# A chunked recurrence with its four batches laid on four groups of 32 partitions

**Profiler page.** How to read it: one execution, slowest core, us unless ns; L and a number is a source line. 1 busy time by engine, 2 the same in 40 slices (tenths; PEclk the granted TensorE clock), 3 DMA queues, 4 the chain that set the end, 5 groups by cost and what they waited for, 6 DMA issues and landing times. The chain is left out here.

```text
span 3830.9 us, 163438 instructions
## 1 busy us (share of the span) xinstructions
PE 3537.2 (92%) x67844; PEld 2775.8 (72%) x68036; DVE 2782.1 (73%) x4539; ACT 2629.8 (69%) x4201; POOL 3005.9 (78%) x1778
## 2 busy tenths in 40 slices
PE   3699817999999999999999999999999999999994
PEld 1577615777777777777777777777777777777773
DVE  6565555677777777777777777777777777777775
ACT  4111123777777777777777777777777777777774
POOL 0222116899999999999999999999999999999991
PEclk8555558999999999999999999999999999999997
DMA  0000041111112111121111121111211111111111
GB/s 25 13 12 12 6 147 34 29 33 33 33 38 61 32 31 31 33 59 40 33 33 32 36 59 33 33 33 33 66 31 31 31 33 41 42 33 33 31 30 54
DMA packets 111075, 142.06 MB, mean 37 GB/s; under 512 B 47120, under 2 KB 55216, under 8 KB 109744
## 3 DMA queue, kind: packets, MB, share of 16 engines
q1 hardware_dynamic: 105312, 135.89, 14.1%
q10 hardware_dynamic: 5712, 5.49, 0.4%
HBM read 30.77 MB, written 4.19 MB: 9 GB/s over the span
## 5 line engine op out<-in xcount | busy, mean ns | idle before, releaser
L491 PE MATMUL R<-wqkv,xt 128*128 (+1 forms) x2304 | 1089.4, 596 | 12.2 <-POOL xt L781 6.6
L491 PEld LDWEIGHTS R<-wqkv,xt 128*128 128x128 f32 x2304 | 395.1, 191 | 295.3 <-issue 281.6
L795 POOL TENSOR_TENSOR rotated_k<-normed_k,scaled_tables 128x1024 f32<-128x1024 f32 x192 | 455.4, 2372 | 183.9 <-DVE normed_k L710 183.9
L792 POOL TENSOR_TENSOR rotated_q<-normed_q,scaled_tables 128x1024 f32<-128x1024 f32 x192 | 454.5, 2367 | 49.5 <-POOL scaled_tables L785 24.6
L799 POOL TENSOR_TENSOR rotated_q<-rotated_q,normed_q 128x1024 f32<-128x1024 f32 x192 | 453.5, 2362 | 15.1
L803 POOL TENSOR_TENSOR rotated_k<-rotated_k,normed_k 128x1024 f32<-128x1024 f32 x192 | 452.6, 2357 | 15.1
L801 POOL TENSOR_TENSOR normed_k<-normed_k,scaled_tables 128x1024 f32<-128x1024 f32 x192 | 454.4, 2367 | 0.0
L797 POOL TENSOR_TENSOR normed_q<-normed_q,scaled_tables 128x1024 f32<-128x1024 f32 x192 | 454.4, 2367 | 0.0
L538 PEld LDWEIGHTS b<-attn_out_t,wo 128*128 128x128 f32 x3072 | 372.9, 192 | 91.1 <-issue 91.1
L681 ACT ACTIVATE attn_out_t<-R 128x1024 f32<-128x1024 f32 x192 | 198.0, 1031 | 289.9 <-PE R L497 289.9
L538 PE MATMUL b<-attn_out_t,wo 128*128 128x128 f32 x3072 | 374.0, 275 | 0.5 <-issue 0.5
(11 more groups left out here) (273 smaller groups left out, 8003.3 us busy)
## 6 DMA issues: line engine op xcount, KB each, us to landing
values_ring<-values_raw SPq DMA_DIRECT2D x1536, 64.0 KB, 2.0
wqkv<-in_Wqkv SPq DMA_DIRECT2D x6, 1536.0 KB, 6.7
features<-big SPq DMA_DIRECT2D x64, 56.0 KB, 2.0
wo<-in_Wo SPq DMA_DIRECT2D x6, 512.0 KB, 3.7
keys_t<-in_zeros SPq DMA_DIRECT2D x5, 512.0 KB, 3.6
w<-in_W ACTq DMA_DIRECT2D x1, 2304.0 KB, 13.4
Y<-in_hidden SPq DMA_DIRECT2D x1, 2048.0 KB, 7.3
memory_res<-in_hidden SPq DMA_DIRECT2D x8, 256.0 KB, 2.9
```

The costliest lines, as they stand in the source:

```text
L491: mm = pe.matmul(region[:, 512 * h:512 * h + 512], x_tile[:, par, :], wf[:, bass.ds(o, 512)], start=True, stop=True)
L792: pool.tensor_tensor(Q4(rotated_q[:, :]), swapped(normed_q[:, :]), table(1), ALU.mult).then_inc(s["q_sin"], 1)
L795: pool.tensor_tensor(Q4(rotated_k[:, :]), swapped(normed_k[:, :]), table(3), ALU.mult).then_inc(s["k_sin"], 1)
```

**Timings so far.**

- median of 3 runs: 3834.74 us (3831.8 to 3840.65)
- the profiled execution: 3832.81 us, span 3830.9 us
- PE busy: 3537.2 us (92%)
- DVE / ACT / POOL busy: 2782.1 / 2629.8 / 3005.9 us
- mean granted TensorE clock: 0.923 of full speed
- TensorE clock between 100 and 550 us: 0.50
- PE busy from 200 to 250 us (in the chunks): 46.52 us of 50
- DVE, ACT and POOL busy in the same stretch: 28.82, 9.00 and 13.75 us

**Task.**

```python
def _mem_loss(p, k_t, v_t):
    W1 = p[:D * D].reshape(D, D)
    W2 = p[D * D:].reshape(D, D)
    pred = jax.nn.silu(k_t @ W1.T) @ W2.T
    return jnp.sum((pred - v_t) ** 2)
...
def step(carry, xs):
    Sm, Wm = carry
    gt, et, tt, at = xs
    Sm = et[:, None] * Sm - tt[:, None] * gt
    Wm = (1.0 - at[:, None]) * Wm + Sm
    return ((Sm, Wm), Wm)
outs = []
for c0 in range(0, S, CHUNK):
    sl = slice(c0, c0 + CHUNK)
    g = _grad_fn(W_state, k[:, sl], v[:, sl]) * GRAD_SCALE
    gn = jnp.maximum(jnp.linalg.norm(g, axis=-1, keepdims=True), EPS)
    g = g * jnp.minimum(MAX_GRAD_NORM / gn, 1.0)
    xs = (jnp.swapaxes(g, 0, 1), eta[:, sl].T, theta[:, sl].T, alpha[:, sl].T)
    (S_state, W_state), Wtraj = jax.lax.scan(step, (S_state, W_state), xs)
    ...
    h = jax.nn.silu(jnp.einsum('btd,btod->bto', q[:, sl], W1t))
    outs.append(jnp.einsum('bto,btpo->btp', h, W2t))
```

**Change tried.** All of the chunk code is rewritten so that batch b lies on partitions 32b to 32b + 31 where features are on partitions; where tokens are, batches 0 and 1 lie on partitions 0 to 63 and batches 2 and 3 on 64 to 127, two side by side. Each product of the four batches then uses different rows and columns of the TensorE array. The hidden and the prediction are each computed twice, in both layouts, in place of the transposes and copies of hidden and error, and the queries' hidden is made in the feature layout only. The per-batch DMA of features is gone (GpSimd stages six rows of all batches with one copy). The sigmoid, formerly clamp, exp, add and reciprocal, is one ScalarE activation from the sigmoid table, and the table is exchanged twice in each chunk for the norm's logarithm and exponential. The update is split, so that W1 is updated ahead of the rest. MT and E become 128 x 2048 instead of 64 x 4096, the value convolution is scaled by 0.2 in the gates, and the product with Wo in the output runs by batch. GpSimd now makes slope, squares and last_mix on 128 partitions (not shown). Hunks below leave out most waits, and most removed lines.

```diff
-        MT = sb("MT", [C, B, S])
-        E = sb("E", [C, B, S])
+        MT = sb("MT", [P, B // 2, S])
...
-                for b in range(B):
+                for g in range(B // 2):
                     for h in range(H2):
                         pe.wait_ge(s["m_ev"], n - 2)
-                        pe.matmul(banks[5 + n % 3][0:C, :], sel[:, b, :], sg[:, i, 512 * h:512 * h + 512],
-                                  start=True, stop=True).then_inc(s["m_mm"], 1)
+                        for half in range(2):
+                            mm = pe.matmul(banks[5 + n % 3][half * C:(half + 1) * C, :], sel[:, 2 * half + g, :],
+                                           sg[:, i, 512 * h:512 * h + 512], start=True, stop=True)
...
-                for b in range(B):
-                    sp.dma_start(features[:, 1 - par, b, :, :], big[b * D:(b + 1) * D, K_:EB + 1, bass.ds(n * C, C)]
-                                 ).then_inc(s["features_loaded%d" % (1 - par)], 16)
...
+                    wait(pe, "rows_staged", c)
+                    wait(pe, "w1_updated", c - 1, loop)
                     for b in range(B):
+                        mm = pe.matmul(FEATURE[rows(b), 0:C], state[rows(b), par, W1T, 0, :], staged[rows(b), par, K_, :],
+                                       start=True, stop=True)
+                    mm.then_inc(s["z_t_made"], 1)
+                    for b in range(B):
+                        mm = pe.matmul(at(TOK, b, 0, D), staged[rows(b), par, K_, :], state[rows(b), par, W1T, 0, :],
                                        start=True, stop=True)
                     mm.then_inc(s["z_made"], 1)
+                    settled(pe)
+                    wait(pe, "state_updated", c - 1, loop)
+                    for b in range(B):
+                        mm = pe.matmul(at(KQ, b, 0, C), staged[rows(b), par, K_, :], staged[rows(b), par, Q_, :],
+                                       start=True, stop=True)
+                    mm.then_inc(s["keys_by_queries"], 1)
+                if here(n, loop):
+                    wait(pe, "rows_staged", n)
+                    wait(pe, "tokens_in_sbuf", n - 1, loop)
+                    wait(pe, "query_hidden", R, loop)
+                    for i in range(3):
+                        for h in range(2):
+                            t = slice(h * C, (h + 1) * C)
+                            mm = pe.matmul(QUERY[t, P + i * GD:P + (i + 1) * GD], staged[t, 1 - par, i, :], ident[t, t], start=True, stop=True)
+                    mm.then_inc(s["tokens_transposed"], 1)
...
+                    wait(pe, "hidden_t_ready", c)
+                    for b in range(B):
+                        mm = pe.matmul(FEATURE[rows(b), C:2 * C], state[rows(b), par, W2T, 0, :], hidden_t[rows(b), par, :],
+                                       start=True, stop=True)
+                    mm.then_inc(s["prediction_t_made"], 1)
                     settled(pe)
                     wait(pe, "hidden_ready", c)
                     for b in range(B):
-                        mm = pe.transpose(pT[0:D, b * C:(b + 1) * C], hidden[:, par, b * D:(b + 1) * D], ident[0:C, 0:C])
-                    mm.then_inc(s["hidden_transposed"], 1)
-                    wait(pe, "hidden_t_in_sbuf", c)
+                        mm = pe.matmul(at(TOK, b, D, D), hidden_t[rows(b), par, :], state[rows(b), par, W2T, 0, :],
                                        start=True, stop=True)
                     mm.then_inc(s["prediction_made"], 1)
                     settled(pe)
-                    wait(pe, "hidden_t_in_sbuf", c)
+                    wait(pe, "error_t_ready", c)
...
+                        mm = pe.matmul(at(DH, b, 0, D), error_t[rows(b), :], state[rows(b), par, W2, 0, :], start=True, stop=True)
+                    mm.then_inc(s["dhidden_made"], 1)
...
                     wait(pe, "dz_weighted", c)
+                    for b in range(B):
+                        mm = pe.matmul(FEATURE[rows(b), 2 * C:2 * C + 2 * D], by_token[half(b), par, 2, of(b)],
+                                       dz_w[half(b), b % 2, :, :].rearrange("p k d -> p (k d)"), start=True, stop=True)
+                    mm.then_inc(s["w1_update_made"], 1)
+                    settled(pe)
                     wait(pe, "error_weighted", c)
                     wait(pe, "keys_by_queries_weighted", c)
+                    o = 512 + 2 * C
                     for b in range(B):
+                        pe.matmul(KQ[rows(b), o:o + 2 * D], hidden[half(b), of(b)],
+                                  error_w[half(b), b % 2, :, :].rearrange("p k d -> p (k d)"), start=True, stop=True)
+                        for k in range(2):
+                            mm = pe.matmul(KQ[rows(b), o + (2 + k) * D:o + (3 + k) * D], error_w[half(b), b % 2, k, :],
+                                           hidden[half(b), of(b)], start=True, stop=True)
                     mm.then_inc(s["update_made"], 1)
                     settled(pe)
+                    wait(pe, "dz_for_queries", c)
                     for b in range(B):
+                        mm = pe.matmul(QUERY[rows(b), 0:C], dz_q[half(b), par, of(b)], kq_weighted[half(b), b % 2, :],
+                                       start=False, stop=True)
+                    mm.then_inc(s["query_z_made"], 1)
...
+                    wait(act, "z_t_made", c)
+                    act.activation(sigmoid_t[:, :], FEATURE[:, 0:C], ACT.Sigmoid).then_inc(s["sigmoid_t_ready"], 1)
+                    wait(act, "z_made", c)
+                    act.activation(by_g(sigmoid[:, :]), both(TOK, 0, D), ACT.Sigmoid).then_inc(s["sigmoid_ready"], 1)
+                    act.activation(by_token[:, 1 - par, :, :].rearrange("p i x -> p (i x)"), QUERY[:, P:P + 3 * GD], ACT.Copy).then_inc(s["tokens_in_sbuf"], 1)
+                if here(c, loop):
+                    act.preload_act_table_set(LN_EXP)
+                    wait(act, "grad_clamped", c)
+                    act.activation(grad_log[:, :], grad_sq[:, :], ACT.Ln).then_inc(s["grad_logged"], 1)
+                    wait(act, "grad_logged", c)
+                    act.activation(grad_inv[:, :], grad_log[:, :], ACT.Exp, scale=-0.5).then_inc(s["grad_rnorm"], 1)
+                    act.preload_act_table_set(SIGMOID)
+                    act.activation(RT[:, cols(R)], DH[:, 512 + 2 * C:512 + 3 * C], ACT.Copy).then_inc(s["read_in_sbuf"], 1)
+                if here(c, loop):
+                    wait(act, "query_z_made", c)
+                    act.activation(sigmoid_q[:, :], QUERY[:, 0:C], ACT.Sigmoid).then_inc(s["query_sigmoid"], 1)
...
+                    TT(hidden_t[:, par, :], FEATURE[:, 0:C], sigmoid_t[:, :], ALU.mult).then_inc(s["hidden_t_ready"], 1)
+                    TT(by_g(hidden[:, :]), both(TOK, 0, D), by_g(sigmoid[:, :]), ALU.mult).then_inc(s["hidden_ready"], 1)
+                    TT(hq_weighted[:, :, :], both(DH, C, C), MT[:, :, cols(R)], ALU.mult).then_inc(s["hidden_by_queries_weighted"], 1)
+                    STT(out=error_t[:, :], in0=FEATURE[:, C:2 * C], scalar=0.2, in1=big[:, V_, cols(c)],
+                        op0=ALU.mult, op1=ALU.subtract).then_inc(s["error_t_ready"], 1)
+                    STT(out=by_g(error[:, :]), in0=both(TOK, D, D), scalar=0.2, in1=by_g(by_token[:, par, 0, :]),
+                        op0=ALU.mult, op1=ALU.subtract).then_inc(s["error_ready"], 1)
+                    dve.tensor_reduce(hidden_norm[:, :], by_g(hidden_sq[:, :]), AX.X, ALU.add).then_inc(s["hidden_norm_ready"], 1)
+                    for g in range(G2):
+                        d = slice(g * D, (g + 1) * D)
+                        ins = STT(out=error_scratch[:, d], in0=error[:, d], scalar=hidden_norm[:, g:g + 1], in1=error[:, d],
+                                  op0=ALU.mult, op1=ALU.mult, accum_out=error_part[:, g:g + 1])
+                    ins.then_inc(s["error_part_ready"], 1)
+                    TT(by_g(dz[:, :]), both(DH, 0, D), by_g(slope[:, :]), ALU.mult).then_inc(s["dz_ready"], 1)
+                    for g in range(G2):
+                        d = slice(g * D, (g + 1) * D)
+                        ins = STT(out=dz_scratch[:, d], in0=dz[:, d], scalar=keys_norm[:, par, g:g + 1], in1=dz[:, d],
+                                  op0=ALU.mult, op1=ALU.mult, accum_out=dz_part[:, g:g + 1])
+                    ins.then_inc(s["dz_part_ready"], 1)
+                    TT(grad_sum[:, :], dz_part[:, :], error_part[:, :], ALU.add).then_inc(s["grad_summed"], 1)
+                    dve.tensor_scalar(grad_sq[:, :], grad_sum[:, :], 1e-12, None, ALU.max).then_inc(s["grad_clamped"], 1)
+                    TT(kq_weighted[:, :, :], both(KQ, 0, C), MT[:, :, cols(c)], ALU.mult).then_inc(s["keys_by_queries_weighted"], 1)
+                    dve.tensor_scalar(momentum_in_w[:, :, :], state[:, par, :, 1, :], big[:, B_, last(c)], None, ALU.mult).then_inc(s["momentum_part"], 1)
+                    dve.tensor_scalar(base[:, :, 1, :], state[:, par, :, 1, :], big[:, EB, last(c)], None, ALU.mult)
```

(186 more changed lines are left out.)

307 lines of the change are left out of this document (96 added, 211 removed).

**Estimate beforehand.** TensorE's batch-after-batch instructions bound the old chunks; afterwards the chunk's chain would, at 11 us instead of 19.9. Fifteen periods saving 134 us, scans 10, head and tail 7 gave about 151 us: 3684 us, between 3655 and 3722.

**Effect.** The kernel now needs 5.6% less time.

| | before | after |
|---|---|---|
| median | 3835.26 us (4 runs, 3831.8 to 3840.65) | 3618.99 us (4 runs, 3616.63 to 3625.06) |
| the profiled execution, its span | 3832.81, 3830.9 us | 3625.06, 3623.2 us |
| PE busy over the span | 3537.2 us | 3346.1 us |
| DVE / ACT / POOL busy | 2782.1 / 2629.8 / 3005.9 us | 2664.5 / 2633.0 / 2968.6 us |
| mean granted TensorE clock | 0.923 | 0.948 |

The ratio is 0.9437 (95% interval 0.9421 to 0.9454): 216 us less, where 151 were predicted.

A forecast was written before the change was run, and what follows sets the result against it.

The forecast's parts named there:

- The way to slower that it named: In the chunks: batches' products don't overlap, doubled forward and table loads add to a 21 us chain; about 3850 us, chance 0.03.
- semaphores and order between engines: Last term of the chunk's period, for waits and ordering among the engines: 2.0 us.
- state to sigmoid and hidden: First term of the chunk's chain, from the state to the sigmoid and the hidden: 1.3 us.
- keys, transposes, last read's product: Chunk chain: the keys, three transposes and the last read's product stand on TensorE ahead of the prediction, 1.5 us.
- prediction and error: Term of the chunk's chain for making the prediction and its error: 1.0 us.
- back product and dz: Term of the chunk's chain for the back product and dz: 1.0 us.
- norms, log, exp: Term of the chunk's chain for the norms, their logarithm and exponential: 1.5 us.
- base work ahead of the weights: Term of the chunk's chain for VectorE's base work before the weights: 0.8 us.
- weights, dz_w, W1 update, state: Term of the chunk's chain for the weights, dz_w, W1 update and state: 1.9 us.
- The table loads: In each chunk, the two table loads were claimed to fit into the chain's waits; no separate time given.
- Head and tail: Beside the fifteen chunk periods and the scans, head and tail were to save 7 us.
- The gates: The scans, 8.7 us each, were to halve, with half of the evictions of aM and eM: 10 us saved.

**Why the prediction was wrong.**

**The cause it named was right.** The forecast was 3684 us, between 3655 and 3722; measured were 3618.99, against 3835.26 before. It said that TensorE bounds the chunks because it works off one batch after another, and that the gain comes from the overlap of the four batches on different rows and columns of the array. With all products of the chunks on the tile of batch 0 (so that batch 0's are made four times and the others' left out), in the same number, shapes and order, the changed kernel takes 3747.21 us, with TensorE busy for 100% of the chunks. So the overlap is worth 128 us of the 216 in the new kernel: 7.6 us of each period (16.0 against 8.3 us) make 115 of them. The way to slower that it named, products of different batches that don't overlap, did not happen. It shows in a group of eight instructions for four batches, 1.04 us on one tile and 0.44 on four. The Trainium skill (TensorE: Matmul & The Clock Gate, Part 3) gives 3.07 times for four row tiles with long moving operands; here, with moving operands of 32 columns and about 0.3 us of latency in each group, it was 1.04/0.44 = 2.4 times.

**The rate of the products was right too.** The prediction worked out 25 ns per instruction on four tiles. In the kernel after, four instructions of four batches start within 0.02 us of each other:

```profile
191.57 0.33 PE L1250 MATMUL bank<-staged,state 32*32 32x64 f32 x4
```

The next four start at 191.68, so four start every 0.107 us or so, 27 ns each, where one tile starts one in 0.107 us. The ratio of 2.4 is lower because a short group pays its latency once either way. The group was forecast at 0.5 us and took 0.44. Only TensorE's busy time for a chunk was put too low, at 5 to 6 us: 82% of 8.3 us are 6.8. The description of the change says that each of the four products has rows and columns of its own, but products over tokens use 64 rows, which two batches share, and products that have tokens as their result use 64 columns, which two share. Such groups of eight took 0.44 us as well.

**The shorter chain counts only behind the overlap.** The sigmoid from the table is worth 35 us with overlap (3654.39 without it) and nothing on one tile (3747.3 beside 3747.21). With both the sigmoid and the transposes as they were before, and the overlap kept, the kernel takes 3660.73 us. The two parts together are thus worth 42 us, and what is left of the change 171 us against before. That rest holds the overlap and also the layout on 128 partitions, the split update and the staging by GpSimd, which no run took apart.

**The step that failed is the sum for the period, 11 us: it was 8.3.** The prediction added seven terms to 9.0 us and then 2.0 us for "semaphores and order between engines". This last term is the one that went most wrong. The timeline of the chunk between the W1 updates at 190.45 and 198.69 us has these pieces:

| term of the prediction | predicted | measured |
|---|---|---|
| state to sigmoid and hidden | 1.3 | 1.89 (190.67 to 192.56) |
| keys, transposes, last read's product | 1.5 | 1.27 (to 193.83) |
| prediction and error | 1.0 | 0.84 (to 194.67) |
| back product and dz | 1.0 | 1.06 (to 195.73) |
| norms, log, exp | 1.5 | 1.41 (to 197.14) |
| base work ahead of the weights | 0.8 | 0.43 (to 197.57) |
| weights, dz_w, W1 update, state | 1.9 | 1.34 (to 198.91) |
| semaphores and order | 2.0 | 0 more |
| sum | 11.0 | 8.24 |

Each measured piece runs to where the next one begins, so it holds its handovers already, and all seven together stay under the 9.0. The timeline of the kernel after shows how short they are (start, duration, what; in brackets the idle time before):

```profile
193.83 0.44 PE L1284 MATMUL bank<-hidden_t,state 32*32 32x64 f32 x8
...
194.44 0.23 DVE L1404 SCALAR_TENSOR_TENSOR error_t<-bank,big 128x64 f32<-128x64 f32 x1 [0.18 <-PE bank L1284]
...
194.76 0.44 PE L1297 MATMUL pair<-state,error_t 32*64 32x32 f32 x8
...
195.51 0.22 DVE L1423 TENSOR_TENSOR dz<-pair,slope 128x64 f32<-128x64 f32 x1
...
196.50 0.17 DVE L1435 TENSOR_SCALAR grad_sq<-grad_sum 128x2 f32<-128x2 f32 x1
...
196.70 0.20 ACT L1370 ACTIVATE grad_log<-grad_sq 128x2 f32<-128x2 f32 x1 [1.55 <-DVE grad_sq L1435]
196.88 0.30 DVE L1441 TENSOR_SCALAR momentum_in_w<-state,big 128x96 f32<-128x96 f32 x1
196.94 0.20 ACT L1373 ACTIVATE grad_inv<-grad_log 128x2 f32<-128x2 f32 x1
197.10 0.28 DVE L1442 TENSOR_SCALAR base<-state,big 128x96 f32<-128x96 f32 x1
197.16 1.28 ACT L1374 ACT_TABLE_LOAD   x1
197.33 0.32 DVE L1444 SCALAR_TENSOR_TENSOR base<-state,big,momentum_in_w 128x96 f32<-128x96 f32 x1
197.57 0.15 DVE L1449 SCALAR_TENSOR_TENSOR weights<-grad_inv,last_mix 128x4 f32<-128x4 f32 x1
...
198.19 0.44 PE L1325 MATMUL bank<-dz_w,by_token 64*32 64x64 f32 x8 [1.28 <-DVE dz_w L1453]
```

A product ends at 194.27 and its user starts at 194.44; that ends at 194.67 and the next product starts at 194.76; VectorE to ScalarE took 0.03 us. So the 2.0 us had nothing left to pay for: by this reckoning the seven terms already had room for the handovers, and the last counted them a second time. With the terms' own 0.8 us too much, this made 2.7 us a chunk, 40 us over 15 periods. Of the 65 us by which the gain was forecast too small, these are 40; head and tail, below, are 20. That the seven terms came out within 0.8 us is partly luck: the first was 0.6 us too small, the other six together 1.4 us too large. Order between engines did cost time, inside the pieces. Between the W1 update's end at 190.67 and the next chunk's first product at 191.57, TensorE works off the rest of the update and the queries' product; and the back product ends at 195.20, but VectorE is still on the error's norms and starts dz at 195.51.

**The table loads fit into waits, as said.** By the trace, the load at 197.16 runs to 198.44 while VectorE and TensorE make the weights and the update, and ScalarE has the next sigmoid only some 1.5 us later. The other load of the chunk ends 1.55 us before the logarithm that needs it. What waits for a load is the copy to RT, at 198.45, and the chunk does not wait for that.

**Head and tail were 20 us too small.** The prediction gave 7 us for both. The last chunk's remainder and the read after it alone, from the last hidden to the last copy to RT, went from 31.9 to 9.1 us: 1.6 periods of the old kernel and 1.1 of the new one, and it was not counted as such. With all products on one tile it took 17.4 us (342.2 to 359.6), also 1.1 periods, so 8.3 of the 22.8 us are the overlap and 14.5 came without it. Another 4.6 us were saved between the end of the scans and the first hidden; their cause is not shown. The gates were sized well: 12.7 us, of them 8.5 from the two scans (8682 to 4424 ns each), for the 10 predicted.

**From 19.9 to 16.0 us without overlap.** The changed kernel on one tile is still 3.9 us per chunk faster than before. Two things account for up to 3.6 of them, by reckoning. TensorE was idle 15.6 of 200 us before, 1.6 us per chunk, and never on one tile. And the instructions of a chunk changed shape 24 times before, above all because the three products of each batch for query and read alternated, and change it 8 times now; with 0.12 us per change, the 16 fewer are 2.0 us at most, since some of them fell next to idle time. Putting back the alternation of the read alone, six changes, cost 0.7 us per chunk and 11.9 us in all; that is the part that is shown. For the queries it wasn't tried.

**What to carry to other kernels.**

Where TensorE is full and its products are much smaller than the array, first count instructions per microsecond: independent small products gained here from other rows and other columns of the array (128 us) before any step of the chain was worth shortening, and the shape should change as seldom as the data allow. Once overlap has made the chain the bound, small steps on it count: here the sigmoid's extra steps, 1.9 us per chunk, cost 35 us. When a period is estimated from pieces that run from one start to the next, handovers are in them, and no term for them comes on top. The end of a software pipeline is worth a term of its own: here it took 1.6 periods before and 1.1 after.

**What the runs showed of the hardware.**

- A matrix instruction of the chunks shows 0.24 to 0.34 us of duration on four tiles and 0.24 to 0.31 us on one, by the medians of its lines; what changes is the distance from start to start, 0.107 us on one tile and about 0.027 us on four. The mean duration tells nothing of the throughput.
- Two batches that shared 64 rows of the array, on columns of their own, overlapped as well as four on rows and columns of their own. The eight instructions of the W1 update (64 rows each) took 0.44 us on four tiles, and 1.06 us on one tile, as these rows of the kernel after and of the run on one tile show:

```profile
198.19 0.44 PE L1325 MATMUL bank<-dz_w,by_token 64*32 64x64 f32 x8 [1.28 <-DVE dz_w L1453]
```

```profile
190.87 1.06 PE L1329 MATMUL bank<-dz_w,by_token 64*32 64x64 f32 x8
```

- The 24 instructions of the rest of the update gained less. They have the same 64 rows, but the program issues six for one batch, all on its tile, before the six of the next. They started from 190.14 to 191.19 us on four tiles, and from 191.72 to 193.40 us on one, which is about 1.6 times as long. That the order of issue is the reason is likely, but no run tried another.
- TensorE did not start the instructions in program order. The product of the queries (line 1342) stands behind the update (line 1336) in the program; its first instructions started at 191.02 us, and the update's last three on other tiles at 191.09, 191.14 and 191.19.
- A change of shape cost time on TensorE at a clock of 0.50, on one tile. Single instructions start 0.107 us apart within a shape, 0.24 us apart where the rows change between 32 and 64, and 0.22 us apart where only the columns change, from 64 to 32: 0.13 and 0.11 us more.
